# A decoder layer's middle issued as a list of single results, two batches at a time

## The chip, the cores and the metric

The kernel runs as one program on one core of a Trainium2 chip. The metric is the device time of one execution in microseconds, median of the runs shown. The core has five engines with a queue of instructions each: TensorE (PE, matmuls and transposes), VectorE (DVE), ScalarE (ACT), GpSimd (POOL) and SyncE (SP), which here only issues DMA transfers. Each engine runs its own instructions in the order in which they are written and meets the others at semaphores. Matmuls write to eight banks of PSUM.

## The reference

Four batches of 512 rows by 512 columns pass through one decoder layer: differential self-attention, cross-attention to a context of 512 rows by 256, and a gated feed-forward block with quantised weights; each is followed by a residual sum and a row normalisation. Cut to what matters here:

```python
x = _layernorm(x + _L0_attn_ref(x, ...))          # 16 heads; p1 v - lam p2 v, rms, gamma, Wo
# cross-attention, within _L0_xattn_ref(x, y, ...):
y_dca, y_main = y[:, -DCA:, :], y[:, :-DCA, :]    # the last 16 context rows have their own weights
q = _ln((x @ Wq + bq).reshape(b, s1, H, HD), qn_w, qn_b)        # per head: 32 columns
k = _ln(kv[..., :HD], kn_w, kn_b); k_dca = _ln(kv_dca[:, :, 0], kn_dca_w, kn_dca_b)
ctx = _attn(qT, k, v) + DCA_WEIGHT * _attn(qT, k_dca, v_dca)    # two softmaxes, 496 and 16 keys
x = _layernorm(x + ctx @ Wo + bo)
x = _layernorm(x + _qlinear(silu(_qlinear(x, gate)) * _qlinear(x, up), down))
```

All of it is computed in single precision: each operand of a matmul is split into a high and a low part, and three products are summed (`products_of_parts`, L91).

## The kernel before

`layer()` makes the projections of self-attention, then its attention in 128 steps (32 blocks of heads, here called heads, in four steps each, one per 128 keys) and six more in which the last results are drained (`STEPS`, `TAIL`). PE makes the scores (L1640) for DVE's row maxima (L2098), and once more transposed (L1663) for ACT's exponentials (L1856); PE multiplies these with the values (L1688), POOL makes partial sums (L2000).

Then comes the **middle**, the subject of the change: all that lies between the two attentions. `MID` (L1288 on) lists it in groups, each a kind and a batch, and each engine walks the same list in its own loop, so the list is the order of work of every engine. The kinds are:

- `c` and `a`: splitting the context and self-attention's output into parts (ACT takes the high part, L1817 and L1949; DVE subtracts for the low part, L2085 and L2198);
- `k`, four head blocks: PE multiplies, ACT subtracts the mean from the bank with a bias (L1907, L1908) and squares (L1915);
- `v`, five results, the last two masked: DVE adds a bias (L2210) and multiplies by a mask (L2213), SP stores;
- `wo`, four: self-attention's last projection; DVE adds the rows of x (L2221) and takes statistics (L2224);
- `x1`: ACT makes the inverse deviations of the rows, DVE normalises them (L2237), SP stores;
- `turn`, four: PE transposes these rows (L1734), ACT and DVE split them (L1969, L2243);
- `q`, four, from the transposed rows; centring and squares as for `k`;
- `kvar`, `qvar`, four each: PE takes the mean of the squares (L1743), ACT its inverse root (L1921, L1923), DVE scales (L2113), ACT applies weight and bias (L1930, L1935), DVE casts the high part into `m_parts` (L2120), POOL subtracts for the low part (L2014), SP stores the pair to DRAM (L1470).

A result takes the next of the eight banks; from the last batch's `wo` on (`FIVE`) only five, as the other three go to the first scores of the cross-attention, which `AHEAD` puts between the middle's last results. PE waits for a bank until its last reader has signalled (`mid_taken`). `m_parts` has three places, `m_centred` seven, the raw values two.

The **cross-attention** (`back()`) is written as generators that the middle's loops advance (`ahead`). Its keys and queries come back from DRAM as stacks in four places (`SLOTS`), on SP's queue. There are 16 heads (blocks) of four steps. Per head DVE takes minima of the scores (L929), copies one column out (L936) and reduces the rest (L937); PE transposes these (L528) and adds them to the transposed scores (L543), of which ACT takes the exponentials (L703). POOL makes partial sums (L841), and where it has time splits weights for later (L852). Searches for the largest weight of the feed-forward block (L962, L967) lie on DVE between the minima of some heads.

## Time and profile before

| | us |
|---|---|
| median of three runs | 1473.33 |
| lowest, highest | 1470.82, 1480.43 |
| the profiled execution | 1471.3 |
| its span on the core | 1469.5 |
| PE busy in it | 1332.6 (91%) |
| DVE, ACT, POOL busy | 990.5, 783.4, 713.5 |
| mean granted clock of PE | 0.968 |

Self-attention ends, and the middle begins, at 654 us of the span; the first transposed score of the cross-attention stands at 887; the cross-attention ends near 1180, and the feed-forward block fills the rest. The share of busy time tells which engine has little room in a stretch. The timeline and the waits tell where it stood still and which instruction released it; the granted clock tells how fast PE was let run.

### The profile page before, as it was taken

To read this page: it belongs to the slowest core of one execution; us is meant where nothing else is said; L and a number is where in the kernel's file an instruction comes from. 1 tells how busy PE (TensorE), PEld (TensorE's weight loads), DVE (VectorE), ACT (ScalarE), POOL (GpSimd) and SP (SyncE) were. 2 spreads that over 40 slices of the span, in tenths; PEclk is the share of its full clock that TensorE was granted. 3 is DMA by queue.
4 is the path that set the end of the run, shared out by engine and by line. 5 is a ranking of instruction groups with operands and counts; after the bars stand their busy time and mean duration, and the time that the engine had idled before them with its cause. 6 is when DMAs were issued, how large, how long until landed. Compare 5 with 4: busy or idle time off the path is not lost.

```text
span 1469.5 us, 20034 instructions
## 1 busy us (share of the span) xinstructions
PE 1332.6 (91%) x6891; PEld 776.2 (53%) x6891; DVE 990.5 (67%) x1582; ACT 783.4 (53%) x1035; POOL 713.5 (49%) x365
## 2 busy tenths in 40 slices
PE   8999988888888888889989778999998999999996
PEld 6777433333333333337767554444443478888885
DVE  7666677877778777745675768888887285444343
ACT  4221466667666666665676365677765523232331
POOL 4333366676776766651121115655666966601011
PEclk9999799999999999999999898999999999999998
DMA  7463212323222221132563646778774337010100
GB/s 275 173 244 130 79 51 66 84 81 87 68 75 79 59 70 55 59 135 103 193 226 147 186 138 183 191 221 248 213 224 143 125 132 292 1 58 0 58 29 29
DMA packets 95277, 184.08 MB, mean 125 GB/s; under 512 B 15300, under 2 KB 17732, under 8 KB 94664
## 3 DMA queue, kind: packets, MB, share of 16 engines
q1 hardware_dynamic: 95176, 182.77, 39.4%
q8 instruction: 59, 0.97, 0.3%
q14 instruction: 42, 0.34, 0.1%
HBM read 113.24 MB, written 68.42 MB: 124 GB/s over the span
## 4 chain that ended last, share of the span: by engine, by line
PE 36%; issue 29%; DVE 13%; POOL 11%; ACT 7%; DMA 3%; SPq 0%; POOLq 0%; ACTq 0%; DVEq 0%
PE self_ps_o L1688 7%; PE self_ps_s L1640 6%; DVE self_neg_max L2098 6%; PE self_ps_t L91 5%; POOL cross_partial L841 4%; PE self_ps_s L91 4%; PE self_ps_t L1663 3%; PE self_ps_t L1673 2%; ACT self_probs L1856 2%; PE self_ps_t L1677 2%; PE self_ps_o L549 1%; PE self_ps_o L91 1%; POOL cross_out L848 1%; PE self_ps_t L1766 1%; POOL f_down_lo L899 1%
## 5 line engine op out<-in xcount | busy, mean ns | idle before, releaser
L2098 DVE TENSOR_REDUCE self_neg_max<-self_ps_s 128x1 f32<-128x512 f32 x512 | 322.9, 683 | 114.4 <-PE self_ps_s L1640 114.3
L1856 ACT ACTIVATE self_probs<-self_ps_t 128x1024 f32<-128x1024 f32 x256 | 248.5, 1022 | 110.0 <-PE self_ps_t L1663 107.2
L2000 POOL TENSOR_TENSOR self_partial<-self_probs 128x1024 f32<-128x1024 f32 x64 | 156.8, 2469 | 158.2 <-ACT self_probs L1856 158.2
L1640 PE MATMUL self_ps_s<-self_k_stack,self_q_stack 48*128 48x512 f32 x512 | 175.8, 445 | 37.1 <-DVE self_neg_max L2098 30.2
L929 DVE TENSOR_REDUCE cross_minima<-self_ps_s 128x32 f32<-128x512 f32 x256 | 162.5, 681 | 22.1 <-PE self_ps_s L520 16.6
L1688 PE MATMUL self_ps_o<-self_probs,self_v 128*32 128x512 f32 x1024 | 140.7, 622 | 24.3 <-DVE self_first L2128 12.6
L2000 POOL TENSOR_TENSOR self_partial<-self_partial,self_probs 128x1024 f32<-128x1024 f32 x64 | 157.4, 2480 | 3.3 <-ACT self_probs L1856 2.2
L703 ACT ACTIVATE cross_probs<-self_ps_t 128x1024 f32<-128x1024 f32 x128 | 125.6, 1021 | 50.9 <-PE self_ps_t L543 48.9
L1640 PEld LDWEIGHTS self_ps_s<-self_k_stack,self_q_stack 48*128 48x128 f32 x512 | 77.4, 193 | 123.4 <-DVE self_neg_max L2098 112.7
L91 PE MATMUL self_ps_t<-f_y_hi,f_up_hi 128*128 128x512 f32 x352 | 137.4, 390 | 0.5 <-DVE f_y_lo L995 0.5
L91 PE MATMUL self_ps_t<-f_y_lo,f_up_hi 128*128 128x512 f32 x352 | 137.0, 389 | 0.0
L2014 POOL TENSOR_TENSOR m_parts<-m_centred,m_parts 128x512 fp32r<-128x512 f32 x32 | 42.1, 1317 | 192.2 <-DVE m_parts L2120 192.2
L1663 PE MATMUL self_ps_t<-self_q_stack,self_k_stack 50*128 50x512 f32 x512 | 129.6, 456 | 0.4 <-ACT self_probs L1856 0.3
L841 POOL TENSOR_TENSOR cross_partial<-cross_probs 128x1024 f32<-128x1024 f32 x32 | 75.7, 2385 | 96.7 <-ACT cross_probs L703 96.7
L1663 PEld LDWEIGHTS self_ps_t<-self_q_stack,self_k_stack 50*128 50x128 f32 x512 | 59.2, 193 | 90.5 <-issue 55.8
L520 PE MATMUL self_ps_s<-cross_k_stack,cross_q_stack 96*128 96x512 f32 x256 | 94.6, 435 | 11.4 <-DVE cross_minima L929 11.4
L909 POOL TENSOR_TENSOR f_x<-f_scaled,f_x 128x512 f32<-128x512 f32 x16 | 20.2, 1288 | 174.6 <-DVE f_scaled L1003 174.4
L1081 DVE SCALAR_TENSOR_TENSOR f_hidden<-self_ps_t,f_s_up,f_silu 128x512 f32<-128x512 f32 x44 | 33.0, 750 | 95.1 <-PE self_ps_t L91 94.7
L543 PE MATMUL self_ps_t<-cross_q_stack,cross_k_stack 100*128 100x512 f32 x256 | 81.9, 422 | 0.2 <-ACT cross_probs L703 0.2
L841 POOL TENSOR_TENSOR cross_partial<-cross_partial,cross_probs 128x1024 f32<-128x1024 f32 x32 | 76.6, 2394 | 0.0
L91 PEld LDWEIGHTS self_ps_t<-f_y_hi,f_up_hi 128*128 128x128 f32 x352 | 66.1, 188 | 15.3 <-DVE f_y_lo L995 1.2
L91 PEld LDWEIGHTS self_ps_t<-f_y_lo,f_up_hi 128*128 128x128 f32 x352 | 66.1, 188 | 13.6
(287 smaller groups left out, 2665.3 us busy)
## 6 DMA issues: line engine op xcount, KB each, us to landing
self_q_stack<-scratch_q SPq DMA_DIRECT2D x192, 64.0 KB, 2.2
self_k_stack<-scratch_k SPq DMA_DIRECT2D x192, 64.0 KB, 2.2
cross_q_stack<-scratch_cq SPq DMA_DIRECT2D x48, 256.0 KB, 5.0
cross_k_stack<-scratch_ck SPq DMA_DIRECT2D x48, 256.0 KB, 6.9
scratch_q<-parts SPq DMA_DIRECT2D x8, 1024.0 KB, 4.0
scratch_k<-parts SPq DMA_DIRECT2D x8, 1024.0 KB, 4.0
scratch_ck<-m_parts SPq DMA_DIRECT2D x16, 512.0 KB, 2.8
scratch_cq<-m_parts SPq DMA_DIRECT2D x16, 512.0 KB, 2.8
```

The costliest lines, as they stand in the source:

```text
L91: mm = pe.matmul(out, stationary[i], moving[j], start=first and n == 0, stop=last and n == len(terms) - 1)
L520: pe.matmul(tile[:, :], q_stack[0:STACK, h % SLOTS, u, n * P:(n + 1) * P], k_stack[0:STACK, h % SLOTS, u, :], start=True, stop=True).then_ ...
L543: mm = pe.matmul(ps_t[i % 2][:, j, :], k_stack[0:ROWS, h % SLOTS, 2 * pair + j, c * P:(c + 1) * P], q_stack[0:ROWS, h % SLOTS, 2 * pair + ...
L703: act.activation(probs[:, st % PB, 2 * pair:2 * pair + 2, :], ps_t[i % 2][:, :, :], ACT.Exp, scale=SCALE).then_inc(slot_read.sem, 1)
L841: pool.tensor_tensor(total, former if c == 1 else total, probs[:, st % PB, 2 * pair:2 * pair + 2, :], ALU.add).then_inc(added.sem, 1)
L929: dve.tensor_reduce(minima[:, col, :], tile[:, :].rearrange("p (g k) -> p g k", k=DCA), AX_X, ALU.max, negate=True).then_inc(scores_read.s ...
L1640: pe.matmul(bank[:, :], q_stack[rows, h % SLOTS, pair, n * P:(n + 1) * P], k_stack[rows, h % SLOTS, pair, :], start=True, stop=True).then_ ...
L1663: mm = pe.matmul(slot[:, g, :], k_stack[rows, h % SLOTS, pair, c * P:(c + 1) * P], q_stack[rows, h % SLOTS, pair, :], start=True, stop=True)
L1688: mm = pe.matmul(ps_o[HW * u:HW * (u + 1), :], v[:, batch, c, head * HW:(head + 1) * HW], probs[:, (TT * h + c) % PB, u, :], start=c == 0, ...
L1856: act.activation(probs[:, st % PB, 2 * pair:2 * pair + 2, :], slot[:, :, :], ACT.Exp, scale=SCALE).then_inc(turn_read, 1)
L2000: pool.tensor_tensor(total, former if c == 1 else total, probs[:, st % PB, heads, :], ALU.add).then_inc(added, 1)
L2098: dve.tensor_reduce(neg_max[:, h % 2, col:col + 1], bank[:, :], AX_X, ALU.max, negate=True).then_inc(scores_read, 1)
```

## The change

The middle becomes a list of single results, batches in twos: `MID` holds (kind, batch, number), and other batches' results stand between one result and those that need it. Taking the inverse root (`kvar`, `qvar`) and applying weight, bias and split (`knorm`, `qnorm`) become separate entries. In detail:

- Nine results (five `v`, four `k` of batch 0) are issued in self-attention's steps 122 to 130, on its three score banks (`early`); the context's first two batches are loaded at head 22 and split in steps 104 to 110.
- On DVE the centring of keys is new (two additions from the bank, formerly ACT); the scaling of heads and the low parts of `a` and `c` go to POOL, the normalising of the rows to ACT (four operations with scale and bias per batch), the masks are multiplied into the bias once, at step 112, and with one operation on each masked value.
- `wo` and `q` wait for each part of their operand by itself. `m_parts` has four places (three for the last eight heads), `m_centred` and the squares eight, the raw values four.
- The stacks of the first cross-attention heads are fetched as the last `wo`, `k`, `v` and `q` end (`slot_free`); the weights lie in another order for that. Thirty scores stand ahead, from the second `q` of batch 2 on, which is where the five banks begin. The last batch's four `qnorm` are done in the cross-attention's steps 0 to 4.
- The copy at L936 is a reduction over one element (L942 after).

```diff
-                    dve.tensor_copy(neg_max[:, h % 2, 16:32], minima[:, :, SEGMENTS - 1])
+                    dve.tensor_reduce(neg_max[:, h % 2, 16:32], minima[:, :, SEGMENTS - 1:SEGMENTS], AX_X, ALU.min)
...
-        MARKED = {4: 0, 7: 1, 19: 2, NLEAD - 1: 3}
+        MARKED, MARKED_LATER = {2: 0, 4: 1}, {5: 2, 9: 3}
...
+    centred = [place(nc, f"m_centred{n}", [S], at_ * KB) for n, at_ in enumerate((188, 190, 192, 194, 196, 198, 200, 64))]
+    squared_heads = [place(nc, f"m_squares{n}", [S], (36 + 2 * n) * KB) for n in range(8)]
+    head_parts = [place(nc, f"m_parts{n}", [2, S], at_ * KB) for n, at_ in enumerate((16, 52, 56, 60))]
...
+    PARTS_AT = [i % 4 if i < NHEADS - 2 * EC else 1 + i % 3 for i in range(NHEADS)]
...
-        MID = (("c", 0), ("k", 0), ("c", 1), ("a", 0), ("v", 0), ("wo", 0), ("kvar", 0), ("x1", 0), ("k", 1), ("a", 1),
-               ("turn", 0), ("kvar", 1), ("c", 2), ("q", 0), ("wo", 1), ("v", 1), ("qvar", 0), ("x1", 1), ("c", 3),
-               ("k", 2), ("a", 2), ("turn", 1), ("kvar", 2), ("wo", 2), ("q", 1), ("v", 2), ("qvar", 1), ("x1", 2),
-               ("k", 3), ("v", 3), ("a", 3), ("turn", 2), ("kvar", 3), ("wo", 3), ("x1", 3), ("q", 2), ("turn", 3),
-               ("qvar", 2), ("q", 3), ("qvar", 3))
...
+        MID = (
+            some("v", 0) + some("k", 0) + some("k", 1) + some("a", 0) + some("kvar", 0) + some("v", 1, 0, 2) + some("a", 1) +
+            some("wo", 0, 0, 2) + some("knorm", 0, 0, 2) + some("wo", 0, 2) + some("knorm", 0, 2) + some("x1", 0) +
+            some("kvar", 1) + some("wo", 1) + some("turn", 0) + some("x1", 1) + some("knorm", 1) + some("v", 1, 2) +
+            some("c", 2) + some("q", 0) + some("turn", 1) + some("qvar", 0) + some("c", 3) + some("q", 1, 0, 2) +
+            some("qnorm", 0) + some("a", 2) + some("q", 1, 2) +
+            some("k", 2) + some("wo", 2) + some("a", 3) + some("qvar", 1) + some("x1", 2) + some("kvar", 2) +
+            some("qnorm", 1) + some("wo", 3) + some("knorm", 2) + some("k", 3) + some("turn", 2) + some("x1", 3) +
+            some("v", 2) + some("q", 2) + some("kvar", 3) + some("turn", 3) + some("qvar", 2) + some("knorm", 3) +
+            some("v", 3) + some("q", 3, 0, 2) + some("qnorm", 2) + some("q", 3, 2) + some("qvar", 3))
+        LAST = some("qnorm", B - 1)
...
+        PRE, PRE_FROM = 2 * EC + 1, STEPS - 6
...
+        early = {PRE_FROM + n: key for n, key in enumerate(mid_keys[:PRE])}
...
+        split_in = {TT * 26 + 2 * n: ("c", n // CC, n % CC) for n in range(2 * CC)}
...
-        FIVE = mid_at["wo", B - 1, 0]
-        mid_bank = [i % 8 if i < FIVE else NS + (i - FIVE) % 5 for i in range(len(mid_keys))]
...
-        AHEAD = {("wo", B - 1, n): 1 for n in range(1, TT)}
-        AHEAD |= {(m, batch, j): 3 for m, batch in (("q", B - 2), ("q", B - 1)) for j in range(EC)}
...
+        AHEAD_FROM = ("q", B - 2, 1)
+        FIVE = mid_at[AHEAD_FROM]
+        mid_bank = [i % NS if i < PRE else (i - PRE + NS) % 8 if i < FIVE else NS + (i - FIVE) % 5
+                    for i in range(len(mid_keys))]
+        AHEAD = {}
+        for m, batch, start, end, count in (("q", B - 2, 1, 2, 1), ("q", B - 2, 2, 4, 2), ("kvar", B - 1, 0, 4, 1),
+                                            ("turn", B - 1, 0, 4, 1), ("qvar", B - 2, 0, 4, 1), ("v", B - 1, 0, 5, 1),
+                                            ("q", B - 1, 0, 4, 2)):
+            AHEAD |= {key: count for key in some(m, batch, start, end)}
...
+        def slot_free(eng, slot):
+            mid_ready(eng, (("wo", B - 1, TT - 1), ("k", B - 1, EC - 1), ("v", B - 1, TT), ("q", B - 1, EC - 1))[slot])
...
+        def upper_head(dve, key):
+            i = heads_at[key]
+            dve.wait_ge(normed_done, i + 1)
+            former = max((n for n in range(i) if PARTS_AT[n] == PARTS_AT[i]), default=None)
+            if former is not None:
+                parts_stored(dve, former)
...
+        def last_uppers(dve, st):
+            if 1 <= st <= EC:
+                upper_head(dve, ("q", B - 1, st - 1))
...
+                NEXT = [("x1", 1, 0), ("wo", B - 1, TT - 1), ("k", B - 1, EC - 1), ("knorm", B - 1, EC - 1),
+                        ("v", B - 1, TT), ("qnorm", B - 2, EC - 1)]
+                LOADS = {("k", 1, EC - 1): lambda: load_c(2), ("v", 1, TT): lambda: load_c(3),
+                         ("turn", 0, EC - 1): lambda: load_x_rows(2), ("turn", 1, EC - 1): lambda: load_x_rows(3),
+                         ("q", 0, EC - 1): lambda: load_a(2), ("q", 1, EC - 1): lambda: load_a(3)}
...
+                    if st in early:
+                        middle(*early[st])
...
-                    if st == STEPS + 2:
-                        for key in mid_keys[:NS]:
-                            middle(*key)
...
+                        act.wait_ge(shifts_done, batch + 1)
+                        for n in range(TT):
+                            row = x_rows[slot][:, n, :]
+                            act.activation(row, row, ACT.Identity, bias=log_var[:, slot, n:n + 1],
+                                           scale=rstd[:, slot, n:n + 1]).then_inc(x1_done, 1)
...
+                    elif m in ("kvar", "qvar"):
+                        i = heads_at[m[0], batch, j]
+                        pool.wait_ge(scale_done, i + 1)
+                        pool.tensor_tensor(head_tile(i), head_tile(i), squares_tile(i), ALU.mult).then_inc(scaled_done, 1)
...
-                def scale_head(m, batch, j):
-                    i = heads_at[m[0], batch, j]
-                    dve.wait_ge(scale_done, i + 1)
-                    tile = centred[:, i % DEPTH, :]
-                    dve.tensor_tensor(tile, tile, squared_heads[:, i % SQ, :], ALU.mult).then_inc(scaled_done, 1)
...
-                    dve.tensor_copy(head_parts[:, i % RING, 0, :].bitcast(F32R), centred[:, i % DEPTH, :]
...
+                def centre_keys(batch, j):
...
+                    tile, bank = head_tile(i), mid_tile(key)
+                    dve.tensor_scalar(tile[:, 0:MAIN], bank[:, 0:MAIN], bias3[:, 1, j:j + 1], None, ALU.add)
...
-                            dve.tensor_scalar(x_rows[:, slot, n, :], a_raw[:, slot, n, :], moments[:, slot, n, 0:1],
-                                              rstd[:, slot, n:n + 1], ALU.subtract, ALU.mult).then_inc(x1_done, 1)
...
+                        dve.scalar_tensor_tensor(log_var[:, slot, :], moments[:, slot, :, 0], -1.0, rstd[:, slot, :],
+                                                 ALU.mult, ALU.mult).then_inc(shifts_done, 1)
...
```

Three places show how this moves instructions. The first is PE at the end of self-attention, step 122 on; `m_c_hi` and `m_c_lo` are the split context, `w_hi` and `w_lo` the weights (figures at the end of names tell buffers apart). Before:

```order
L1677 MATMUL self_ps_t<-self_partial,self_ones 32x512 x4
L1688 MATMUL self_ps_o<-self_probs,self_v 32x512 x4
L1663 MATMUL self_ps_t<-self_q_stack,self_k_stack 128x512 x4
L1688 MATMUL self_ps_o<-self_probs,self_v 32x512 x4
L1663 MATMUL self_ps_t<-self_q_stack,self_k_stack 128x512 x4
```

After:

```order
L1799 MATMUL self_ps_t<-self_partial,self_ones 32x512 x4
L1810 MATMUL self_ps_o<-self_probs,self_v 32x512 x4
L1785 MATMUL self_ps_t<-self_q_stack,self_k_stack 128x512 x4
L91 MATMUL self_ps_s<-w_hi,m_c_hi_107 128x512
L91 MATMUL self_ps_s<-w_lo,m_c_hi_107 128x512
L91 MATMUL self_ps_s<-w_hi,m_c_lo_109 128x512
L91 MATMUL self_ps_s<-w_hi,m_c_hi_107 128x512
L91 MATMUL self_ps_s<-w_lo,m_c_hi_107 128x512
L91 MATMUL self_ps_s<-w_hi,m_c_lo_109 128x512
L1810 MATMUL self_ps_o<-self_probs,self_v 32x512 x4
L1785 MATMUL self_ps_t<-self_q_stack,self_k_stack 128x512 x4
```

Six matmuls of one value result now stand between a step's scores and its products with the values, nine times over.

The second is DVE where the heads of a batch are finished. Before, scaling (L2113) and casts (L2120) alternate, and the rows are normalised (L2237) behind them:

```order
L2113 TENSOR_TENSOR m_centred<-m_centred,m_squares 128x512 x2
L2120 CAST m_parts<-m_centred 128x512
L2113 TENSOR_TENSOR m_centred<-m_centred,m_squares 128x512
L2120 CAST m_parts<-m_centred 128x512
L2113 TENSOR_TENSOR m_centred<-m_centred,m_squares 128x512
L2120 CAST m_parts<-m_centred 128x512 x2
L2237 TENSOR_SCALAR m_x_in<-m_a_raw,m_moments,m_rstd 128x512 x4
```

After, the scaling (L2124) is POOL's, between its subtractions for `a` (L2089) and for the heads (L1485); this is POOL's queue at the start of the middle:

```order
L2089 TENSOR_TENSOR m_y_lo_101<-m_a_raw_103,m_y_hi_99 128x512 x4
L2124 TENSOR_TENSOR m_centred_117<-m_centred_117,m_squares_125 128x512
L2124 TENSOR_TENSOR m_centred_118<-m_centred_118,m_squares_126 128x512
L2124 TENSOR_TENSOR m_centred_119<-m_centred_119,m_squares_127 128x512
L2124 TENSOR_TENSOR m_centred_120<-m_centred_120,m_squares_128 128x512
L2089 TENSOR_TENSOR m_y_lo_102<-m_a_raw_104,m_y_hi_100 128x512 x4
L1485 TENSOR_TENSOR m_parts_133<-m_centred_117,m_parts_133 128x512
L1485 TENSOR_TENSOR m_parts_134<-m_centred_118,m_parts_134 128x512
L1485 TENSOR_TENSOR m_parts_135<-m_centred_119,m_parts_135 128x512
L1485 TENSOR_TENSOR m_parts_136<-m_centred_120,m_parts_136 128x512
```

DVE keeps the casts alone; POOL's queue, which held only the 32 subtractions here, has three kinds of work.

The third is DVE at the middle's end. `cross_minima` are the first head's minima of the scores. After:

```order
L1479 CAST m_parts_133<-m_centred_121 128x512
L1479 CAST m_parts_134<-m_centred_122 128x512
L1479 CAST m_parts_135<-m_centred_123 128x512
L1479 CAST m_parts_136<-m_centred_124 128x512
L2215 TENSOR_TENSOR m_v_116<-self_ps_t,m_bv 128x512
...
L935 TENSOR_REDUCE cross_minima<-self_ps_s 128x32 x5
L1479 CAST m_parts_134<-m_centred_117 128x512
L1479 CAST m_parts_135<-m_centred_118 128x512
L1479 CAST m_parts_136<-m_centred_119 128x512
L1479 CAST m_parts_134<-m_centred_120 128x512
```

The casts of batch 3's keys stand ahead of its first value addition, and the last cast shown writes to the place (134) of the first of its group of four.

## Rows read from the trace of the kernel before

**Rows 1.** Windows: stretch, us, busy (instructions) PE, PEld, DVE, ACT, POOL; clock; DMA share; GB/s.

```profile
632.90:654.45 21.55, 17.27 (x127) 4.79 (x123) 8.88 (x6) 15.88 (x20) 16.87 (x7) 1.00 0.34 105
654.00:887.00 233.00, 201.06 (x866) 153.79 (x859) 146.70 (x238) 133.41 (x243) 42.15 (x32) 0.94 0.51 174
880.00:890.00 10.00, 3.83 (x9) 2.54 (x9) 8.65 (x12) 5.08 (x8) 4.57 (x4) 0.65 0.64 229
1000.00:1050.00 50.00, 49.22 (x288) 20.47 (x287) 44.74 (x71) 38.16 (x39) 30.82 (x15) 1.00 0.88 251
```

**Rows 2.** PE's waits, 654 to 887: total us, times, longest.

```profile
PE self_ps_s L520 <- DVE cross_minima L929: 8.2, 3, 7.3
PE self_ps_t L91 <- ACT m_squares L1921: 8.2, 1, 8.2
PE self_ps_s L528 <- DVE cross_neg_max L937: 4.7, 1, 4.7
```

**Rows 3.** Chain of waits, 625 to 900: start, us, what.

```profile
654.45 6.12 PE self_ps_s L91 x36
...
686.72 0.87 PE self_ps_t L1743 x2
...
774.53 6.80 PE self_ps_s L91 x30
...
818.07 9.14 DMA scratch_ck<-m_parts
```

**Rows 4.** Timeline of PE: start, us, engine, line, operation, count [idle before, releaser].

```profile
751.64 1.47 PE L1734 MATMUL self_ps_t<-self_ident,m_x_in 128*128 128x128 f32 x12
...
886.76 1.05 PE L543 MATMUL self_ps_t<-cross_q_stack,cross_k_stack 100*128 100x512 f32 x2
...
1128.87 0.37 PE L528 MATMUL self_ps_s<-self_ident,cross_neg_max 128*32 128x128 f32 x1 [6.06 <-DVE cross_neg_max L937]
```

**Rows 5.** Timeline of ACT: the first exponentials of cross-attention heads.

```profile
887.86 1.02 ACT L703 ACTIVATE cross_probs<-self_ps_t 128x1024 f32<-128x1024 f32 x1 [3.46 <-PE self_ps_t L543]
...
909.39 1.00 ACT L703 ACTIVATE cross_probs<-self_ps_t 128x1024 f32<-128x1024 f32 x1
...
925.55 1.92 ACT L703 ACTIVATE cross_probs<-self_ps_t 128x1024 f32<-128x1024 f32 x2
...
1027.44 1.92 ACT L703 ACTIVATE cross_probs<-self_ps_t 128x1024 f32<-128x1024 f32 x2
...
1044.51 1.92 ACT L703 ACTIVATE cross_probs<-self_ps_t 128x1024 f32<-128x1024 f32 x2
```

**Rows 6.** Groups of instructions, 654 to 887: count | busy us, mean ns | idle before.

```profile
L2113 DVE TENSOR_TENSOR m_centred<-m_centred,m_squares 128x512 f32<-128x512 f32 x32 | 30.0, 939 | 17.6 <-ACT m_squares L1923 17.6
L2120 DVE CAST m_parts<-m_centred 128x512 fp32r<-128x512 f32 x32 | 16.7, 522 | 14.4 <-DMA scratch_ck<-m_parts 6.1 <-ACT m_centred L1932 3.9 <-DMA scratch_cq<-m_parts 2.7
L2237 DVE TENSOR_SCALAR m_x_in<-m_a_raw,m_moments,m_rstd 128x512 f32<-128x512 f32 x16 | 10.5, 717 | 0.1
L1024 DVE CAST cross_k_stack<-cross_key_rows 4x2048 fp32r<-4x2048 f32 x3 | 3.7, 1224 | 0.1
...
L1935 ACT ACTIVATE m_centred<-m_centred,m_affine 128x512 f32<-128x512 f32 x16 | 12.9, 804 | 3.1 <-DVE m_centred L2113 3.1
...
L2014 POOL TENSOR_TENSOR m_parts<-m_centred,m_parts 128x512 fp32r<-128x512 f32 x32 | 42.1, 1317 | 192.2 <-DVE m_parts L2120 192.2
```

**Rows 7.** Line 936: instructions, ns min/median/max, first and last start.

```profile
L936 DVE COPY cross_neg_max<-cross_minima x16: 174/708/4683, 863.0 to 1123.5; 128x16 f32<-128x16 f32 x16
```

**Rows 8.** Timeline of DVE and POOL: the peak searches, and the last copy.

```profile
1025.72 0.66 DVE L967 TENSOR_REDUCE f_peaks<-f_peek 128x1 f32<-128x512 f32 x1
...
1034.48 1.61 DVE L962 TENSOR_REDUCE f_peaks<-f_up_hi 128x1 f32<-128x1408 f32 x1
...
1123.46 4.68 DVE L936 COPY cross_neg_max<-cross_minima 128x16 f32<-128x16 f32 x1
...
1123.20 4.91 POOL L852 TENSOR_TENSOR o_w_lo<-o_w_raw,o_w_hi 128x512 fp32r<-128x512 f32 x4
```

More of the change, by code:

```diff
@@ L339, in load_v @@
             else:
[L340 removed]
+                middle["values_free"](sp)
                 middle["values_stored"](sp, batch)
@@ L781, in scalar @@
                 h, c = divmod(key[1], TT)
+                middle["last_norms"](act, key[1])
                 if c == 0 and 0 <= h - 3 < FC:
```

520 lines of the change are left out of this document (277 added, 243 removed).

## The prediction

> **What bounds the kernel now.** I read the busy times first, by windows [rows 1]: TensorE (PE) is the fullest engine in each long stretch, so the end moves only where PE idles, waits or runs slowly. In the cross-attention (1000 to 1050 us) PE is busy 49.22 of 50 us at full clock; in the middle, from the first cross-attention key to the first transposed cross score (654 to 887), only 201.06 of 233, at a granted clock of 0.94, DVE 146.70, ACT 133.41. That stretch is what the change rewrites. The waits of PE in it [rows 2] show what is to be seen there: the three items hold 21.1 of the 31.9 idle us, and each is a bank or a score held by an engine that was itself waiting: PE 8.2 us for L1921 on ACT, 4.7 for L937 and 8.2 for L929 on DVE. The chain [rows 3] tells what stood behind the first: a store of head parts that took 9.14 us to land, with DVE's casts queued behind it, ACT behind DVE. PE is therefore the engine to count; the others only where it waits for them.
>
> **How much of the middle is not work.** From the chain and the timeline [rows 3, 4], at full clock: a key head 6.12/3 = 2.04 us (36 matmuls, 12 each); an operation of 12 matmuls over 512 columns 2.72 (0.227 each: 30 of them 6.80), so `wo` and `q` 2.72 and `v` (6) 1.36; a head's mean (its two passes) 0.87; the transposes of a head 1.47/3 = 0.49. Per batch 4 x 2.04 + 5 x 1.36 + 4 x 2.72 + 4 x 2.72 + 8 x 0.87 + 4 x 0.49 = 45.6, four batches 182.6, plus some 28 cross scores ahead at 0.227 = 6.4: 189.0 us. The stretch from 654.45 [rows 3] to 886.76 [rows 4] is 232.3. So **43.3 us are not work**: 31.9 idle (233.00 less 201.06, [rows 1]), the remaining 11.4 slow matmuls after the waits: in 880 to 890, with the longest wait (7.3, [rows 2]) in it, the granted clock is 0.65 [rows 1], and half speed (1.2 of 2.4 GHz) doubles each matmul. Each idle us thus cost another 11.4/31.9 = 0.36.
>
> **The change, part by part.**
>
> *A, the order of the middle.* Every wait of [rows 2] comes from lists in which whole groups follow each other on each engine. The new list takes single results, and puts another batch's matmuls between a result and its reader: `wo` of batch 1 (4 x 2.72) now stands between x1 of batch 0 and its transposes, so the normalised rows are hidden although ACT makes them: 4 x 0.80 by the nearest row, L1935, for 4 x 0.72 at L2237 [rows 6]. `wo` and `q` wait for one part instead of four. Four places instead of three take the casts from behind one store's landing. I take all of the 43.3 us as gained, then put back the waits that I can find in the new order:
>  (1) The first transposes and `kvar` need self-attention's last bank read: its last mean (0.87) and two operations of ACT on it (at most 0.80 each by L1935): 2.5 at most, 2.2 taken.
>  (2) The casts of batch 3's keys now stand ahead of the last values' additions on DVE, and PE's banks, five by then, wait for them: about 3, from four casts of 0.52 with a POOL operation of 1.32 between (L2014, [rows 6]), less what PE has in hand.
>  (3) The fourth cast of batch 2's queries needs the place of the first, whose store has to land: 9.14 in the worst case of before [rows 3], nothing if it is out in time. I take 4, near the middle, since the stores stand in one queue with the gathers of the first stacks.
>  Sum 9.2, and slow matmuls after them 9.2 x 0.36 = 3.3. A without the early keys: 43.3 - 9.2 - 3.3 = **30.8**, bounds 13 (DVE and POOL taking turns, below) and 43.3.
>
> *B, nine early results in self-attention's last steps.* Five `v` and four key heads, 5 x 1.36 + 4 x 2.04 = 15.0 us of PE work, run before 654.45. There PE is busy 17.27 of the last 21.55 us [rows 1], so 4.3 are free; the rest pushes the tail out, unless POOL or ACT, busy 16.87 and 15.88, pace it anyway. Hidden: at least 4.3, at most 15.0. I take 7.0, nearer the low end, because the early work alone is over three times what PE has free there. The splits of c at steps 104 to 110 cost nothing while POOL and ACT have the slack of these numbers; if not, 4 x 0.8 on ACT (L1935, [rows 6]). **7.0**.
>
> *C, the copy at L936 becomes a reduction.* L936 ran 16 times, 174 ns at least, 708 median, 4683 at most [rows 7]: 0.53 us each over what it takes alone. How much of DVE's time reaches the end in a cross head? A head with the peak searches (0.66 + 1.61 us of DVE work, [rows 8]) takes 1044.51 - 1027.44 = 17.07, one without 925.55 - 909.39 = 16.16 [rows 5]: 0.91 for 2.27, 0.40 per us. So 15 x 0.53 x 0.40 = 3.2, bounds 0 (PE is busy throughout) and 8. **3.2**.
>
> *D, the last of these copies*: 4.68 us at 1123.46, while POOL ran four operations of `o_w_lo` (4.91 from 1123.20, [rows 8]); PE then waited 6.06 for L937 [rows 4]. A reduction takes 0.17 to 0.66 there (L937's own 0.66 is over 31 times the elements). PE had nothing else, so 4.68 less 0.3 arrives: **4.4**, bounds 0 and 4.5. The Trainium skill (SBUF — State Buffer, section Who interferes with whom) says that a DVE copy and a GpSimd instruction exclude each other on a shared port pair for one whole instruction, and that a reduction never does; by its letter the copy's wait would end with the first POOL operation, 4.91/4 = 1.2 (an estimate), and D would be 1, the total 3.4 later. The measured 4.68 spans almost all four, so I go by the row.
>
> *E, the first cross head.* From its first exponential (887.86) to the second head's (909.39) it took 21.53, against 16.16 later [rows 5]: 5.4 to be had. Thirty scores ahead instead of 27, and the stacks fetched as the last `wo`, key, value and query free their places, should recover some; but the last four query norms now run in cross steps 0 to 4: 4 casts, 4 affine steps on ACT (0.80), 4 subtractions on POOL (1.32), ahead of its partial sums. **+2**, bounds -3 and 5.
>
> *F, costs elsewhere.* Two mask multiplications on DVE in self-attention (at most 0.94 each, L2113, more if POOL blocks them as at 1123) and two of the key-row copies (1.22 each, L1024, [rows 6]) moved out of the middle into cross heads: **-3**, bounds -6 and -1. New DMA: none; the same transfers, c two batches earlier, where the queue was idle (DMA share 0.34 just before the middle, [rows 1]).
>
> Sum: 30.8 + 7.0 + 3.2 + 4.4 + 2 - 3 = 44.4. Waits in a list of 116 results that I did not place: I allow 4, as much as the largest I found. 40 us off the profiled execution's own 1471.3 (span 1469.5) gives **1431**; that execution lies 2.0 below the median of the runs, 1473.33.
>
> **The rivals.**
> *Half the gain: DVE and POOL take turns.* POOL's work in the middle rises from 42.1 us (L2014, [rows 6]) to about 100: 28 multiplications and 20 subtractions more, four subtractions fewer, at 1.32. DVE keeps 146.70 - 30.0 - 16.7 - 10.5 = 89.5 (without L2113, L2120, L2237; the splits that leave about pay for the key centring that comes), and 28 casts at 0.52, 104. If neither runs while the other does, the two need 204, where my sum leaves the stretch 232.3 - 30.8 - 15.0 = 186.5: 17.5 later, **1448** (1440 to 1459, with a few of PE's waits on top). For it: L2113 took 0.94 in the middle, beside POOL's subtractions, against 0.72 for L2237, and the copy at 1123 outlasted four POOL operations [rows 8]. The Trainium skill's rule named under D speaks for it, since it lets casts and multiplications on GpSimd exclude each other. Against: 32 casts beside 32 POOL operations took 0.52 on average, so most did not wait for a POOL operation of 1.32 [rows 6].
> *Slower: five banks.* From the second query head of batch 2 on, 28 results (24 before, from the last `wo` on) share five banks, since the first cross scores hold the other three; now keys' means and the last values are among them. A bank is free when its reader on DVE, ACT or POOL's chain is done. If each of the 28 finds its reader held by one POOL operation and one cast, 1.32 + 0.52, PE waits 28 x 1.84 x 1.36 (slow matmuls after) = 70 us: 1431 + 70 = **1501**. It decides at 40/(28 x 1.36) = 1.05 us a result for no gain, 1.4 for slower by 1%. Against: four results of about 1.8 us each lie between a bank's uses, over 7 us for its reader.
> *Little gain.* The first stacks were late because DMA was late, not because places were: the share is 0.64 in 880 to 890, and 232 us held the middle's transfers at 174 GB/s, which 190 would need at 213 [rows 1]. Then the last wait stays (8.2 and 4.7, with slow matmuls 17.5) and the early keys only lengthen the tail (7.0): 40 - 24.5 = 15.5; with half of what is left of A (30.8 - 17.5) lost as well, 9: **1462** (1456 to 1470). The old trace speaks against it: before that wait L929, not a transfer, is named.
>
> **How the numbers follow.** Forecast 0.61, half gain 0.24, little gain 0.09, five banks 0.06. The forecast's own range, with B's and E's bounds and the placed waits doubled or gone, is 1412 to 1440; taking in half gain's likelier part the range is **1411 to 1455**, which leaves out the slower case, little gain and the far ends of the others (0.2). A measurement of this kernel can tell about 1% (14.7 us). Faster by more: forecast and half gain, nearly all, 0.84; within 1%: little gain and half gain's end, 0.10; slower 0.06.
>
> **What would show it.** A right: from the first exponential of cross-attention back to self-attention's last sums under 205 us, and PE idle there under 15. B: self-attention's last exponential no more than 8 later. C: the minima's copies gone and cross heads 0.2 shorter. D: PE without the 6 us wait near the cross-attention's end. Wrong: a PE wait over 5 in the middle on a cast or a store; casts over 2 us; a second cross head later than 18 us after the first.

## The result, and the profile after

The changed kernel took 1462.03 us (median of 7 runs, 1455.17 to 1472.90), the kernel before beside it 1471.93: a ratio of 0.993 (95% interval 0.990 to 0.996), some 10 us less, where 40 were forecast. That lies above the stated range of 1411 to 1455. The profiled execution of the changed kernel took 1456.49 (span 1454.6), the second shortest of the seven, so it shows 14.9 us of gain against the span before, 1469.5; the five longer ones ran at a lower granted clock (last section). Of the runs below, one execution of the one with the query norms in the middle (1479.32) was in the slow state and is left out.

The stretches answer to [rows 1]: the middle up to the first transposed score, the first cross heads up to the sixth maxima, the steady heads up to the last maxima, and the rest. Windows of the profile after; columns as in [rows 1]:

```profile
666.32:870.22 203.90, 186.09 (x791) 141.16 (x792) 104.82 (x180) 125.92 (x218) 100.30 (x78) 0.96 0.56 185
870.22:945.09 74.87, 68.81 (x352) 32.03 (x356) 58.17 (x98) 45.69 (x50) 49.97 (x26) 0.91 0.66 176
945.09:1114.79 169.70, 166.47 (x968) 71.01 (x960) 143.99 (x241) 122.93 (x129) 107.06 (x51) 1.00 0.77 219
1114.79:1454.60 339.81, 323.23 (x1518) 249.22 (x1518) 157.94 (x244) 117.37 (x178) 131.52 (x82) 0.99 0.23 84
```

The same cuts in the profile before:

```profile
654.45:886.76 232.31, 200.37 (x858) 153.49 (x858) 146.46 (x238) 132.99 (x242) 42.05 (x32) 0.94 0.51 174
886.76:953.70 66.94, 65.66 (x353) 31.70 (x355) 54.46 (x93) 41.27 (x43) 41.52 (x20) 0.93 0.67 179
953.70:1128.06 174.36, 166.51 (x968) 71.04 (x960) 152.82 (x240) 123.49 (x129) 111.57 (x54) 0.99 0.75 215
1128.06:1469.50 341.44, 324.76 (x1518) 249.42 (x1518) 157.92 (x244) 116.80 (x177) 127.09 (x79) 0.98 0.23 82
```

The reader sees the books: self-attention ends 11.9 us later (666.32 for 654.45), the middle is 28.4 shorter, the first heads 7.9 longer, the steady heads 4.7 shorter, the rest 1.6 shorter. The middle was forecast at 186.5 and took 203.9; the first heads were forecast 2 shorter. These two fell short by 17.4 and 9.9 us, and 25 are missing in all; the rest of the books nearly cancels. DVE's work fell by 42 us there and POOL's rose by 58, as forecast; PE is still idle for 17.8 us (203.90 less 186.09) at a granted clock of 0.96.

PE's waits in the middle after (total, times, longest) answer to [rows 2]:

```profile
PE self_ps_s L522 <- DVE cross_minima L935: 8.3, 4, 3.4
PE self_ps_s L522 <- DVE m_v L2218: 4.7, 1, 4.7
PE self_ps_t L91 <- DVE m_centred L2204: 3.0, 1, 3.0
PE self_ps_t L91 <- ACT self_log_ms L1984: 0.8, 1, 0.8
PE self_ps_t L1887 <- ACT self_squares L2007: 0.7, 1, 0.7
```

Two of the three waits of [rows 2] are gone, those for ACT's squares (8.2) and for the first maxima (4.7). The third, of the first cross scores for DVE's minima, is as large in sum as before, 8.3 for 8.2, but in four pieces of at most 3.4 where one had been 7.3. With the new one for a value (4.7) the first cross scores (L522) now hold 13.0 of the 17.8 idle us, all waits for DVE. The chain of waits tells what held DVE (start, us, what); it answers to [rows 3]:

```profile
799.88 2.22 ACT m_x_rows L2059 x3
802.12 0.38 SPq L1591
802.54 8.10 DMA scratch_cv<-m_v
810.75 0.76 DVE m_v L2218
811.56 0.79 PE self_ps_s L522
...
838.68 4.06 POOL m_parts L1485 x3
842.76 0.36 SPq L1459
843.75 0.90 SPq L343
844.69 6.88 DMA scratch_cv<-m_v
851.67 0.75 DVE m_v L2218
852.42 1.95 DVE cross_minima L935 x4
...
857.24 5.93 DMA scratch_cq<-m_parts
863.26 0.43 DVE m_parts L1479
863.69 0.61 DVE cross_minima L935
864.35 0.80 PE self_ps_s L522
```

Three times the chain runs through a store. A batch has five values and there are four places. The fifth value of batch 2 needs the place of the first, whose store SP issued at 802.5 only, behind the store of the normalised rows that had waited for ACT, and which took 8.1 us to land. DVE's own rows (start, us, [idle before, releaser]):

```profile
810.75 0.75 DVE L2218 SCALAR_TENSOR_TENSOR m_v<-self_ps_s,m_masks,m_bv 128x512 f32<-128x512 f32 x1 [9.17 <-DMA scratch_cv<-m_v]
...
851.67 0.75 DVE L2218 SCALAR_TENSOR_TENSOR m_v<-self_ps_o,m_masks,m_bv 128x512 f32<-128x512 f32 x1 [6.56 <-DMA scratch_cv<-m_v]
...
863.26 0.43 DVE L1479 CAST m_parts<-m_centred 128x512 fp32r<-128x512 f32 x1 [5.77 <-DMA scratch_cq<-m_parts]
```

The first of these values is itself read from a bank that a score needs (`self_ps_s`). The other two waits stand ahead of the minima in DVE's order, and the minima free the banks of PE's next scores. Only the last of the three was in the prediction. PE's wait of 3.0 us, for DVE's centring of batch 3's keys, is of another kind: ahead of it stand four casts in a row, beside four POOL operations. First DVE, then POOL:

```profile
788.64 3.55 DVE L1479 CAST m_parts<-m_centred 128x512 fp32r<-128x512 f32 x4
...
789.12 5.43 POOL L1485 TENSOR_TENSOR m_parts<-m_centred,m_parts 128x512 fp32r<-128x512 f32 x4 [4.10 <-DVE m_parts L1479]
```

### The profile page after: what moved, and what is told of

Same layout as the page of the kernel before. It is cut to its first block, busy times and chain, and to the rows that moved or that the text cites. A ratio compares the mean times of both kernels' runs of the same rounds, so it can differ in the third digit from the quotient of the medians.

```text
span 1454.6 us, 20011 instructions
## 1 busy us (share of the span) xinstructions
PE 1331.9 (92%) x6891; PEld 774.2 (53%) x6891; DVE 946.3 (65%) x1541; ACT 782.0 (54%) x1019; POOL 783.4 (54%) x421
## 4 chain that ended last, share of the span: by engine, by line
PE 37%; issue 30%; DVE 13%; POOL 11%; ACT 5%; DMA 3%; SPq 0%; POOLq 0%; DVEq 0%; ACTq 0%
PE self_ps_o L1810 8%; PE self_ps_s L1762 6%; DVE self_neg_max L2231 6%; PE self_ps_t L91 6%; POOL cross_partial L846 5%; PE self_ps_s L91 4%; PE self_ps_t L1785 3%; PE self_ps_t L1795 2%; PE self_ps_t L1799 2%; ACT self_probs L1977 2%; PE self_ps_o L91 1%; POOL cross_out L853 1%; PE self_ps_t L1887 1%; POOL f_down_lo L905 1%; DMA scratch_cv<-m_v 1%
## 5 line engine op out<-in xcount | busy, mean ns | idle before, releaser
L1810 PE MATMUL self_ps_o<-self_probs,self_v 128*32 128x512 f32 x1024 | 139.8, 618 | 22.9 <-DVE self_first L2247 11.9
L707 ACT ACTIVATE cross_probs<-self_ps_t 128x1024 f32<-128x1024 f32 x128 | 125.6, 1020 | 49.9 <-PE self_ps_t L545 48.3
L846 POOL TENSOR_TENSOR cross_partial<-cross_probs 128x1024 f32<-128x1024 f32 x32 | 75.9, 2392 | 87.6 <-ACT cross_probs L707 87.6
L522 PE MATMUL self_ps_s<-cross_k_stack,cross_q_stack 96*128 96x512 f32 x256 | 100.4, 448 | 19.0 <-DVE cross_minima L935 14.1
L522 PEld LDWEIGHTS self_ps_s<-cross_k_stack,cross_q_stack 96*128 96x128 f32 x256 | 47.6, 195 | 59.1 <-DVE cross_minima L935 46.2
L2077 POOL TENSOR_TENSOR rotated<-rope_products 128x512 f32<-128x512 f32 x16 | 26.1, 1634 | 93.2 <-DVE rope_products L2159 92.9
```

The source lines that it names most:

```text
L522: pe.matmul(tile[:, :], q_stack[0:STACK, h % SLOTS, u, n * P:(n + 1) * P], k_stack[0:STACK, h % SLOTS, u, :], start=True, stop=True).then_ ...
L707: act.activation(probs[:, st % PB, 2 * pair:2 * pair + 2, :], ps_t[i % 2][:, :, :], ACT.Exp, scale=SCALE).then_inc(slot_read.sem, 1)
L846: pool.tensor_tensor(total, former if c == 1 else total, probs[:, st % PB, 2 * pair:2 * pair + 2, :], ALU.add).then_inc(added.sem, 1)
L1810: mm = pe.matmul(ps_o[HW * u:HW * (u + 1), :], v[:, batch, c, head * HW:(head + 1) * HW], probs[:, (TT * h + c) % PB, u, :], start=c == 0, ...
```

## The experiments

Theory 1 (places): DVE stands at stores that hold a place, and the minima behind it hold PE. Theory 2 (turns, the half-gain rival): casts on DVE and the multiplications moved to POOL keep each other waiting. Of each profile the tables give the middle as cut above ("stretch"), PE's idle time and clock in it, and the first cross heads. The kernels ran in several groups; each ratio is taken against the kernel before in the same group, whose medians lay between 1471.2 and 1473.8.

| run | time, us (runs) | interval of the ratio | stretch | PE idle | clock | first heads |
|---|---|---|---|---|---|---|
| before | 1471.9 | | 232.3 | 31.9 | 0.94 | 66.9 |
| the change | 1462.0 (7) | 0.990-0.996 | 203.9 | 17.8 | 0.96 | 74.9 |
| the change again | 1461.2 (4) | 0.986-0.994 | 205.1 | 19.4 | 0.96 | 77.0 |
| five value places | 1450.2 (4) | 0.979-0.993 | 195.4 | 14.7 | 0.98 | 74.2 |
| and part places | 1451.0 (4) | 0.979-0.989 | 194.5 | 14.3 | 0.98 | 76.4 |
| queue order alone | 1452.3 (4) | 0.982-0.990 | 202.8 | 18.0 | 0.96 | 76.5 |
| casts as reductions | 1461.1 (10) | 0.989-0.994 | 205.5 | 19.3 | 0.95 | 76.2 |
| no early results | 1455.4 (4) | 0.985-0.989 | 211.2 | 13.7 | 0.98 | 75.9 |
| query norms in the middle | 1457.0 (9) | 0.988-0.992 | 202.6 | 18.7 | 0.97 | 76.2 |
| places, maxima first | 1442.9 (4) | 0.975-0.980 | 198.6 | 8.7 | 0.94 | 77.4 |
| and casts as reductions | 1439.4 (4) | 0.975-0.979 | 185.2 | 6.7 | 1.00 | 74.8 |
| and later loads | 1439.6 (4) | 0.973-0.983 | 184.9 | 6.5 | 1.00 | 72.3 |

**Five places for values.** The edit, with a wait of POOL's first partial sums for the last stores, under which the new place lies:

```diff
-    v_raw = [place(nc, f"m_v{n}", [E], at_ * KB) for n, at_ in enumerate((156, 158, 160, 162))]
+    v_raw = [place(nc, f"m_v{n}", [E], at_ * KB) for n, at_ in enumerate((156, 158, 160, 162, 164))]
+    V_AT = [i % 4 for i in range(10)] + 2 * [2, 3, 0, 1, 4]
...
```

> The change, with a fifth place for the raw values of batches 2 and 3. Theory 1 (places): the fifth value of a batch waited on DVE 9.2 and 6.6 us for the store of the first, and the minima behind it held PE's first cross scores for 4.7 and 3.4 us. Both waits go; with the slow matmuls after them the stretch from self-attention's end to the first transposed cross score shrinks from 206 to about 195, and the time from 1462 to about 1451. Theory 2 (DVE and POOL take turns): the casts, 0.88 us on average, set the pace of DVE; the stretch shrinks by under 4 us, as the next cast waits longer.

Theory 1's numbers came: the stretch fell to 195.4, the time to 1450. Both waits for value stores are gone. But the next gate took 8.5 us where it had taken 5.8 (DVE, then PE):

```profile
856.17 0.43 DVE L1484 CAST m_parts<-m_centred 128x512 fp32r<-128x512 f32 x1 [8.46 <-DMA scratch_cq<-m_parts]
...
857.25 0.79 PE L522 MATMUL self_ps_s<-cross_k_stack,cross_q_stack 96*128 96x512 f32 x1 [7.38 <-DVE cross_minima L935]
```

**And four places for head parts to the end of batch 2.** The fourth is a new one.

```diff
-    head_parts = [place(nc, f"m_parts{n}", [2, S], at_ * KB) for n, at_ in enumerate((16, 52, 56, 60))]
+    head_parts = [place(nc, f"m_parts{n}", [2, S], at_ * KB) for n, at_ in enumerate((16, 52, 56, 60, 168))]
...
-    PARTS_AT = [i % 4 if i < NHEADS - 2 * EC else 1 + i % 3 for i in range(NHEADS)]
+    PARTS_AT = [i % 4 for i in range(NHEADS - 2 * EC)] + [4, 1, 2, 3, 1, 2, 3, 1]
```

> As the run with five places for values, and the fourth place for head parts kept through batch 2's queries. Theory 1: the cast that waited 5.8 us for a store no longer does, PE's wait of 2.4 us goes, 3 to 5 us less than with the values alone (about 1447). Theory 2: no more than 1 us less, since POOL's subtractions behind the casts take their time anyway.

A miss for theory 1's number, though the cast no longer waits for a store: nothing was gained, since a third gate stood behind the second. Rows of PE, DVE and SP:

```profile
864.68 1.22 PE L545 MATMUL self_ps_t<-cross_q_stack,cross_k_stack 100*128 100x512 f32 x2 [7.14 <-DMA cross_q_stack<-self_m_lo]
...
839.41 0.28 DVE L950 TENSOR_TENSOR self_m_lo<-self_ps_s,self_m_hi 32x128 fp32r<-32x128 f32 x1
...
850.69 4.78 SPq L1465 DMA_DIRECT2D scratch_cq<-m_parts  x4
855.52 0.58 SPq L330 DMA_DIRECT2D cross_q_stack<-self_m_hi  x1
856.14 0.58 SPq L330 DMA_DIRECT2D cross_q_stack<-self_m_lo  x1
```

The first head's maxima were ready at 839.7. On SP's queue they stood behind four stores that wait for POOL, and were sent at 855.5.

**The order of the queue alone.** Four places as in the change; the rows' store goes behind the stores of batch 2's values, the load of batch 0's values behind those of batch 3.

```diff
-                NEXT = [("x1", 1, 0), ("wo", B - 1, TT - 1), ("k", B - 1, EC - 1), ("knorm", B - 1, EC - 1),
-                        ("v", B - 1, TT), ("qnorm", B - 2, EC - 1)]
+                NEXT = [("x1", 1, 0), ("wo", B - 1, TT - 1), ("k", B - 1, EC - 1), ("v", B - 1, TT), ("v", B - 1, TT),
+                        ("qnorm", B - 2, EC - 1)]
...
-                    elif m == "x1":
+                    elif m == "x1" and batch < B - 1:
                         store_x1(batch)
+                    if key == ("v", B - 2, TT):
+                        store_x1(B - 1)
```

> The change with four places for values as it has, but on SP's queue the store of batch 3's rows (1 MB) stands behind the stores of batch 2's values instead of ahead of them, and the load of batch 0's values behind the stores of batch 3's. If the fifth value waited because its store stood behind these transfers, DVE's waits of 9.2 and 6.6 us fall under 4 and the stretch from self-attention's end to the first transposed score from 204 to about 197 (1455). If four places for five values are too few whatever the order, the waits stay above 6 us (1461).

DVE's waits for values fell from 9.2 and 6.6 to 6.5 and 1.4 us, so the order made a part of them; but its cast then waited 10.1 us for the query store, and PE 9.0, and the stretch hardly moved. The median is lower all the same (1452), with an interval that touches the change's. Of this profile's gain over the change's, the part ahead of the middle is the larger: the sums of the 27th self-attention head start at 578.4 us in place of 587.0, though up to there the two kernels issue the same instructions. From the 30th head's sums to the first transposed score it is 236.2, against 237.3 and 238.5 in the two profiles of the change. So the order alone is worth 1 to 2 us.

**Casts as reductions over one element.**

```diff
-            dve.tensor_copy(head_parts[PARTS_AT[i]][:, 0, :].bitcast(F32R), head_tile(i)).then_inc(head_hi, 1)
+            dve.tensor_reduce(head_parts[PARTS_AT[i]][:, 0, :].bitcast(F32R), head_tile(i).unsqueeze(2), AX_X, ALU.max
+                              ).then_inc(head_hi, 1)
```

> The change, with each of the 32 casts of head parts done as a reduction over one element (a tensor_reduce, which should not be held by POOL). Theory 2: the casts, 0.88 us on average with 0.39 at least, take 0.66 each whatever POOL does, POOL's operations return from 1.37 to 1.29, PE's wait of 3.0 us behind four casts goes, the second to fourth cross head lose the 5.6 us that the last query heads cost there: 8 to 12 us less, 1452. Theory 1: DVE gets 6 us back, but waits for the stores all the same: 2 to 4 us less.

The line of the casts in the change, then of the reductions (ns min/median/max):

```profile
L1479 DVE CAST m_parts<-m_centred x32: 394/854/1519, 692.5 to 887.4; 128x512 fp32r<-128x512 f32 x32
```

```profile
L1479 DVE TENSOR_REDUCE m_parts<-m_centred x32: 652/686/689, 696.8 to 892.0; 128x512 fp32r<-128x512 f32 x32
```

So the turns are real, and the reductions end them: PE's wait of 3.0 falls to 0.6. The time did not move; PE's wait for the fifth value grew from 4.7 to 7.9. So by themselves the turns cost nothing here: the gates behind them took what they gave back. The Trainium skill (SBUF — State Buffer, section Who interferes with whom) has reductions never held, and these rows agree, none above 0.69. By its rule whoever issues first holds the shared ports for one whole instruction. The longest cast here, 1.52 where the shortest took 0.39, fits a wait for no more than one POOL subtraction (1.26 to 1.50); the 4.68 of the old copy beside four does not, and stays unexplained.

**The kernel before with the reduction at L936 alone.**

> The kernel before, with the copy at L936 alone done as a reduction. By the prediction's steps C and D: PE's 6.1 us wait at the last copy falls to 1.6, and cross heads get 0.2 us shorter each: 7.6 us less in all, 1464. Rival (what the changed kernel's trace suggests): heads stay at 17.06 us since PE sets their pace, and only the last wait goes: 4 us less, 1468. By the rule that a copy is held for one POOL operation only, 1 us less.

1464.6 (interval 0.989 to 0.995). In its profile the steady heads take as long as in the change (windows), and PE's wait near the last maxima fell from 6.1 to 1.6 (waits):

```profile
954.21:1123.92 169.71, 166.43 (x968) 71.02 (x960) 143.98 (x241) 122.94 (x129) 106.98 (x51) 1.00 0.77 219
```

```profile
PE self_ps_s L528 <- DVE cross_neg_max L937: 1.6, 1, 1.6
```

Of the 4.7 us, 4.0 are step D: the last two maxima lie 16.62 apart instead of 20.65. Another 0.5 is one earlier head (17.05 for 17.59). The other steady heads stay 17.06 apart, so C is nearly nil. The median shows 8 (interval 7 to 16); what the other 3 are, the profile does not say. By the profiles a third of the whole change's gain (4.7 of 14.9) is this one line, by the medians most of it.

**The maxima first on the queue**, on top of the added places for values and head parts.

```diff
-                        ("v", B - 1, TT), ("qnorm", B - 2, EC - 1)]
+                        ("v", B - 1, TT), ("v", B - 1, TT)]
```

(`next` is called as often as the key stands in the list.)

> As the run with five places for values and four for head parts, and on SP's queue the transfer of the first head's maxima into the stacks stands ahead of the stores of batch 2's queries instead of behind them. In that run PE waited 7.1 us for this transfer before the first transposed score. If the queue's order is the cause, the wait falls under 2 us, the stretch from 194.5 to about 187, the time from 1451 to about 1444. Rival: the transposed scores then wait for the stacks themselves or for PE's last results, and under 3 us are gained.

PE's wait before the first transposed score fell from 7.1 to 1.6, its idle time to 8.7 and the time to 1442.9. The stretch of this one profile does not show it, for a reason of its own: in its first 30 us the granted clock was 0.73, 0.50 and 0.75, and the first transposes of batch 0's rows came 53.8 us after its start, where all the other kernels with nine early results have 44.2.

**And casts as reductions.**

> As the run before it, with the casts of head parts as reductions over one element. Theory 2 in its weaker form (turns of DVE and POOL cost once the stores no longer hold the minima): PE's wait of 3.0 us behind four casts goes and the 1.4 us one shrinks, 3 to 6 us less (1440). Theory 1 alone: no more than 2 us either way, as the reductions, 0.66 us each, save little over casts of 0.88.

```profile
667.34:852.50 185.16, 178.42 (x792) 136.94 (x792) 101.64 (x180) 127.70 (x221) 99.34 (x80) 1.00 0.60 198
```

With the gates gone, the stretch (windows) is near what the prediction had put for the change itself, 186.5, though of other parts (below). The median is 3.5 lower than the run before it, with intervals that overlap. The profiles tell it better from those first transposes on, where the slow start is left out. Windows from there to the first transposed score: the change, both kinds of places, the maxima first, and casts as reductions:

```profile
710.54:870.22 159.68, 143.33 (x606) 108.50 (x605) 81.23 (x138) 97.70 (x168) 74.48 (x58) 0.95 0.58 189
714.38:864.68 150.30, 137.48 (x606) 105.34 (x604) 82.97 (x138) 100.04 (x171) 77.64 (x60) 0.97 0.63 204
719.55:864.29 144.74, 137.47 (x606) 105.34 (x604) 82.95 (x138) 98.67 (x169) 75.56 (x59) 0.99 0.61 199
711.57:852.50 140.93, 135.66 (x607) 104.28 (x605) 78.20 (x138) 99.47 (x171) 74.47 (x61) 1.00 0.64 205
```

The places are worth 9.4 us, the order of the queue 5.6 and the turns 3.8, 18.8 in all. The same reductions in the change as it stands gave nothing (161.3): the turns show only once the other gates are gone. Each step is read from one profile; the change repeated has 160.9 here, and the five later profiles of this middle, with nine, four or no early results, 140.7 to 141.0.

**The first cross heads.** One run puts the last query norms back into the middle:

> The change with the last batch's four query norms done at the end of the middle instead of in cross steps 0 to 4. If these norms cost the first cross heads their time, the stretch from the first transposed score to the sixth maxima falls from 75 to about 67 us, as before the change; the first transposed score comes up to 8 us later, since DVE's minima stand behind four casts. Theory 1 takes no side on the sum: between 3 us less and 3 more. If the copies of rows at cross steps 5 and 9 and the stacks' DMA cost it, it stays at 75.

The first heads stayed at 76, but not because the norms are free. From the second head's maxima to the sixth's it took 66.4 us in place of 72.5, while the second head's maxima came 9.8 us after the first transposed score instead of 2.4. The norms cost about the same in either place. The trace of the run with casts as reductions names a transfer: the third head's maxima, issued at 880.6 behind the load of batch 1's values and the fifth head's stacks, at a DMA share of 1.08 (rows of SP and PE):

```profile
880.61 0.59 SPq L330 DMA_DIRECT2D cross_q_stack<-self_m_lo  x1
...
889.44 0.84 PE L545 MATMUL self_ps_t<-cross_q_stack,cross_k_stack 100*128 100x512 f32 x2 [4.22 <-DMA cross_q_stack<-self_m_lo]
```

```diff
         middle["store_last"](sp)
-        load_v(1)
...
+            if h == 0:
+                bias(2)
...
+            if h == 1:
+                load_v(1)
```

> As the run with the first head's maxima ahead on the queue and the casts as reductions; in the cross-attention's start the transfer of the third head's maxima stands ahead of the loads of batch 1's values and of the fifth head's stacks, and the former go two heads later. In that run PE waited 4.2 us for this transfer, landing 9 us after its issue. If SP's order costs the first cross heads their time, the wait goes with the slow matmuls after it: the stretch from the first transposed score to the sixth maxima falls from 75 to about 69, the time from 1439 to about 1434. Rival: the four deferred query norms on DVE and POOL cost it, and it stays above 73.

That wait went, and the first heads fell from 74.8 to 72.3 here and 70.2 in the later profile of the same kernel; another wait, 2.0 us for a stack itself, came in this one. The median did not move (1439.6 for 1439.4). So this transfer made 2.5 to 4.6 of the 8 us; the rest is open.

**The early results.** Without them in the change, and without them in the mended version:

> The change without the nine early results: as before, three stand in self-attention's second step after the last, the others in the middle. By the prediction's step B the early results hide 7 of their 15 us, so this is 7 us slower than the change (1469). Theory 1 (places): what the early results hid in the tail is small, since PE had only 4 us free there, and time gained before a late store is spent waiting for it; 0 to 4 us slower (1462 to 1466), the waits for the stores of values shorter or as long.

> As the run before it, without the nine early results (three stand in the second step after self-attention's last, as before the change). By the prediction's step B, 7 us slower. By the measured tail, in which 15 us of early work pushed self-attention's end out by 10 to 11, it is 4 us slower, now that no store eats the difference in the middle; if the early results cost clock in the tail in some executions, the same or up to 5 us faster.

> The changed kernel unchanged, beside the three others on the same chip, for its spread: its seven executions so far lie between 1455 and 1473 with granted clocks of 0.978 to 0.959. If that spread is the kernel's own, the new ones cover at least 8 us and the median lies near 1462; if it was the session's, under 4 us as the runs of before.

The change without early results was not slower: 1455.4, where the change took 1462.0 and, repeated, 1461.2 (1452.2 to 1464.9). In the mended version, the later loads included, it was 1437.4 without them (interval 0.972 to 0.978) and 1439.6 with them: no difference. The same two kernels and one with four early results were then run together, on another chip and with five rounds each:

> The version with the later loads and only four early results (5.4 us of PE work) instead of nine (15.0). If the tail hides what PE has free there (4.3 us) and nothing more, self-attention's end moves out by 1 to 2 us instead of 10, and this is as fast as nine early results, 3 to 4 us faster than none. If early results cost beyond their own work, it lies nearer the version with none and that one is the fastest of the three.

> The version with the later loads and all nine early results, beside the other two. By the tail's free time 4 us faster than none early; by the prediction's step B 7 faster; if the early results bring nothing, equal within 2 us.

> The version with the later loads and no early results, beside the other two. By the tail's free time the slowest of the three by 4 us; if early results cost beyond their own work, the fastest.

| early results | time, us | interval of the ratio | 27th to 30th self head's sums | 30th head's sums to the first transposed score |
|---|---|---|---|---|
| none | 1441.2 (1435.5 to 1442.0) | 0.975-0.980 | 49.9 | 223.0 |
| four | 1440.0 (1438.6 to 1449.6) | 0.976-0.982 | 47.5 | 223.1 |
| nine | 1431.2 (1430.2 to 1432.2) | 0.969-0.974 | 45.9 | 218.4 |

```profile
662.89:847.84 184.95, 178.41 (x791) 136.93 (x791) 100.37 (x180) 127.55 (x221) 99.17 (x79) 1.00 0.60 197
847.84:918.01 70.17, 65.82 (x352) 30.82 (x356) 56.36 (x97) 44.00 (x48) 47.66 (x25) 0.95 0.74 207
```

The windows of the one with nine, the middle and the first heads, stand above. Early results begin behind the 30th head's sums, so what differs ahead of that is no work of theirs: there the granted clock was 0.90 with none, 0.96 with four and 1.00 with nine. From that point on nine are worth 4.6 us, and the profiles of the earlier two runs show the same, 218.3 with nine and 222.9 with none. That the rest of the 10 us between these medians is theirs, no run shows. Free time in the tail is not the measure, or four would have had some of it. In the change, where the gates hold the middle, the same count gives nothing: 236.2 without early results, 237.3 and 238.5 with them. With nine, this version took 0.972 (0.969 to 0.974) of the time of the kernel before here, and 0.978 (0.973 to 0.983) in the earlier run.

## Why the prediction was wrong

**The order of the middle (A), the step that failed.** It took all 43.3 us of non-work as gained and put back what it could find: 9.2 us of waits and 3.3 of slow matmuls, with 4 more allowed for waits that it had not placed. PE's work over this list takes 178.4 us at a granted clock of 1.00 (casts as reductions, window above). So the change's 203.9 hold 25.5 of non-work: 17.8 idle and 7.7 of slow matmuls. The three placed waits were there and smaller: (1) 1.5 for 2.2, (2) 1.4 for 3, (3) 2.4 for 4. The waits that were not placed came to 12.1 (4.7, 3.4, 3.0, 1.1) where 4 were allowed. The fault has a name: the prediction checked the places of the head parts against the stores' landing, and not those of the values, five into four, behind the same queue. It also counted each gate alone, though they stand in a row: the run with five places took away the first two and the third grew, and a transfer of maxima stood behind that one. Taken away one after the other they gave back the 18.8 us.

**The sum of the work** was short as well. Its 189.0 measured 191.2, in the profiles without early results, where the clock was 1.00. And of the 15.0 us of early results the last, a key head of 2.0, runs behind the point at which the middle is cut. So 174.0 was counted where 178.4 was to be done. That the mended middle came to 185.2 where the forecast has 186.5 is partly luck: 178.4 of work with 6.7 idle, and no slow matmuls.

**Slow matmuls.** 0.36 us for each idle us was near: 7.7/17.8 = 0.43. After the wait of 3.0 us, for one, PE started matmuls 0.43 us apart until 795.75, and 0.23 after.

**B.** Right in kind and too large: 4.6 of 15.0 us hidden, 7.0 forecast, and that only with the gates gone. In the change as it stands the early results were worth nothing.

**C** was wrong: steady heads did not get shorter, 17.06 for 17.07 between their maxima; PE, busy 166.5 of 169.7 us there, sets their pace, as the lower bound had it. **D** was right, 4.0 to 4.7 for 4.4. **E** had the wrong sign: the first heads took 7.9 us more, 2 less were forecast. From the first exponentials to the second head's it took 22.2 us, 21.5 before. The deferred norms cost some 6 us there, a transfer of maxima behind loads 2.5 to 4.6, and the first transposed score comes 16.5 us earlier. **F** cannot be told: the 27th head's sums start between 578.4 and 587.3 us in the profiles of this case, whatever the kernel.

**The rivals.** Little gain had the number, 1462, and the wrong mechanism in part: not that stacks came late, but stores, in the same queue. Half gain had a real mechanism and the wrong size: the turns of DVE and POOL cost 3.8 us, hidden until the other gates were gone, where 17.5 were put. Five banks did not bind: PE waited for the three banks of the scores, and once, 3.0 us, for one of the eight.

## What to carry to other kernels

When an order is rewritten, list each buffer that a store has to free, count its places against the results that pass between two stores, and read from the queue what the store stands behind; then take the gates away one after the other, since the second takes over what the first gives back. A time that does not move when one gate is removed does not clear that gate. On an in-order queue, what the next stage waits for goes ahead of what nobody waits for yet. And when two profiles are compared, start the stretch where the kernels' orders first differ: what lies ahead belongs to the execution.

## What was not expected of the hardware

- Executions of one kernel scatter with the clock: the seven spans of the change run from 1452.9 at a granted clock of 0.978 to 1471.0 at 0.959, with the others in order between them. Why the clock falls in one execution and not in the next, no run here shows.
- A reduction over one element takes 0.65 to 0.69 us for 512 columns beside POOL's work, a cast 0.39 to 1.52.
- A transfer of maxima (16 x 128) took 8 to 9 us from issue to its reader where the DMA share was above 1 (1.06 and 1.08).
